# Two layers of group norm, channel attention and local fractal measures: PSUM keeps the differences of the logs, and GpSimd forms eight-row sums and a square

## The chip, the cores and the metric

The kernel runs on eight cores of one Trainium2 chip, each core with one image of the batch of eight. Nothing is exchanged between cores. The metric is the time of one execution in microseconds (us) on the device, that of the slowest core. In the names used here TensorE is PE, VectorE is DVE, ScalarE is ACT, GpSimd is POOL and SyncE is SP.

## The reference

The input x is (8, 128, 128, 256), fp32. Two layers each add their result to their input; each takes the group norm (32 groups of 8 channels) of its input first.

```python
x = x + L0(_gn(x))       # gamma * (v @ softmax(v.T @ v)) + v, v the pixels of an image by 256 channels
x = x + L1(_gn(x))
# L1:
x = (x - xmin) / (xmax - xmin + EPS)                   # over the whole image
measures = stack([_box_sum(x, k) for k in (2, 4, 8, 16)], -1)     # k x k box sums, zero padded
log_m = log(measures + EPS)
alphas = einsum('bhwcs,s->bhwc', log_m, lr_c) / sum(lr_c ** 2)    # slope of log_m over log k
excite = sigmoid(relu(alphas.mean((1, 2)) @ w1 + b1) @ w2 + b2)
sim = (a * b).sum(-1) / (norm(a) * norm(b) + EPS)      # a: log_m less its mean, b: the fitted line
alpha_norm = (alphas - moving_mean) / sqrt(moving_var + BN_EPS) * gamma + beta
return sim * sigmoid(alpha_norm) + (1 - sim) * x * excite
```

## The kernel before

The first stages load the image, form the 256 x 256 Gram matrix on TensorE, work out the softmax and the affine factors of both layers, and write the input of layer 1's box sums into `big` (pixel column w on the partitions; image row and channel along the free dimension). A minimum and a maximum over the image end this part at about 230 us of the span.

The rest is a loop over 32 **units**. Unit u has half f = u // 16 of the channels (128) and chunk n = u % 16 of eight image rows: 128 x 1024 elements. A box sum over rows and columns is made in two steps. VectorE adds rows: `row_pairs` writes sums of two rows into `t2`, `fours` writes sums of four rows into `t4` (a ring of four blocks of eight rows; three rows past the end are in `t4_end`). TensorE adds columns: `box` multiplies a row of `t2` or `t4` (128 columns by 128 channels, as weights) with a band matrix and accumulates in PSUM. Box 0 (size 2) takes one row of `t2` for each image row, box 1 (size 4) one of `t4`, box 2 (size 8) two of `t4`, box 3 (size 16) four of `t4`: 8, 8, 16 and 32 matmuls a unit. There are four regions of PSUM, `first`, `second`, `third_ps` and `fourth`, one for each box, and they are all the PSUM. The four logs are taken by ScalarE (`log`, L534): log 0 into `quad`, log 1 into `third` (both SBUF), logs 2 and 3 in place in PSUM. The region `first` is used twice: when log 0 has read it, eight transposes (`turn`, L440) put the unit's rows of `big` there, channel-major, and ScalarE's `offset` (L540) carries them to SBUF.

VectorE then makes six passes over the logs: d21 (L963, log 2 less log 1), d02 (L968), d30 (L972), and from them the curve (L976, into `quad`), the slope (L977, into `line`) and the rest (L981, into `norm`). Squares of curve, rest and slope are summed to a norm by two DMAs that add in SBUF, issued from GpSimd's queue (L301 and L308). Curve's square is made by VectorE in even units (L983) and by ScalarE in odd ones (L546).

**Order on each engine**, written out by hand:
- TensorE, unit u: box 0, box 1, box 2, first half of box 3, turn, second half of box 3 (in the first unit of a half the turn stands after box 1). Box 2 waits for d02 of the unit before, box 3 for d30 of the unit before.
- ScalarE, step u: log 0, (square of the curve of u - 1), log 1, square of the rest of u - 1, offset, log 2, log 3, and then the tail: `invert` (four activations, unit u - 2: L578, L582, L584, L586) interleaved with the square of the slope and `sigmoid` (four activations, unit u - 1: L557, L565, L567, L569).
- VectorE, step u: similarity of u - 3 (L887), row pairs of u + 1 (L846), product (L891), squared norm of u - 2 (L903), `gated` (L897), fours of u + 1 (L867, or L873 and L874), and the six passes of u.
- GpSimd, step u: first norm DMA of u - 1 (`rest_of_norm`), a DMA that adds to the output in memory (`second_part`, L314), second norm DMA of u - 1 (`whole_norm`).
- SyncE stores the offset rows of each unit to the output.

After the last unit the squeeze and excite gate is worked out and each unit's gated part is added to the output by a DMA (L291).

Of the kernel before, what the change touches and what calls it, by code (L numbers as in the profile page):

```python
# [7 lines left out]
ALU = mybir.AluOpType  # L8
# [8 lines left out]
CH = C // 2  # L17
# [9 lines left out]
FOURS = 4  # L27
# [12 lines left out]

SLOPE = 10.0 * LN2
LINEAR_SCALE = 1.0 / math.sqrt(20.0)
CURVE_SCALE = 1.0 / math.sqrt(6.0)
REST_SCALE = 1.0 / math.sqrt(30.0)
# [23 lines left out]
def mk_conv_preact(nc, xw, xc, gamma, w1, b1, w2, b2, bn_gamma, bn_beta, bn_mean, bn_var, out):  # L68
    with ExitStack() as ctx:  # L69
# [12 lines left out]
        t4 = sb("t4", [W, FOURS * ROWS, CH])  # L82
# [48 lines left out]
        C_EPS, C_TINY, C_GN = range(3)  # L131
# [18 lines left out]
        t2_ready, t4_ready = sem("t2_ready"), sem("t4_ready")  # L150
        boxed = [sem(f"boxed{k}") for k in range(4)]
# [5 lines left out]
        curve_squared = [sem("curve_squared_by_dve"), sem("curve_squared_by_act")]  # L157
# [11 lines left out]
        out_stored = sem("out_stored")  # L169
        dve_done, act_done = sem("dve_done"), sem("act_done")  # L170
# [34 lines left out]
        def four_row(f, r):  # L205

            return t4_end[:, r - H, :] if r >= H else t4[:, r % (FOURS * ROWS), :]

        def units_before_fours(f, b):

            if b == CHUNKS:
                return f * CHUNKS
            if b >= FOURS:
                return f * CHUNKS + b - FOURS + 2
            return f * min(CHUNKS - FOURS + b + 2, CHUNKS)

# [37 lines left out]
        def _(pool):  # L254
            g = nc.gpsimd
            g.memset(x_rows[:, :, C:C + 1], 1.0).then_inc(ones_set, 1)
# [4 lines left out]
            for j, value in enumerate((EPS, TINY, GN_EPS)):  # L261
                g.memset(cst[:, j:j + 1], value).then_inc(pool_const, 1)
            made = 7
# [32 lines left out]

            def rest_of_norm(v):

                pool.wait_ge(curve_squared[v % 2], v // 2 + 1)
# [37 lines left out]
        def _(pe):  # L337
# [81 lines left out]
            def box(u, k, dst, rows=range(ROWS)):  # L419

                f, n = of(u)
                for j in rows:
# [9 lines left out]
                if rows[-1] == ROWS - 1:  # L432
                    ins.then_inc(boxed[k], 1)
# [9 lines left out]
            for u in range(UNITS):  # L443
# [32 lines left out]
        def _(act):  # L476
# [95 lines left out]
            def invert(u, part):  # L572
# [8 lines left out]
                if part == 1:  # L581
                    a.activation(n, n, ACT.Exp, scale=0.5).then_inc(invert_steps, 1)  # L582
                elif part == 2:
                    a.activation(n, n, ACT.Ln, bias=const(C_EPS)).then_inc(invert_steps, 1)  # L584
                else:
                    a.activation(n, n, ACT.Exp, scale=-1.0).then_inc(inv_ready, 1)  # L586
# [10 lines left out]
            for i in range(UNITS + 2):  # L597
# [3 lines left out]
                if 0 <= v < UNITS and v % 2:  # L601
                    square_curve(v)
# [27 lines left out]
        def _(dve):  # L630
# [222 lines left out]
            def fours(u):  # L853

                for f, b, k in blocks_for(u):
                    before = units_before_fours(f, b)
                    if before:
                        dve.wait_ge(boxed[3], before)
# [6 lines left out]
                    at = ROWS * (b % FOURS)  # L865
                    if a:
                        d.tensor_tensor(t4[:, at:at + ROWS, :], t2[:, a:a + ROWS, :], t2[:, a - 2:a + ROWS - 2, :], ALU.add  # L867
                                        ).then_inc(t4_ready, 1)
                        continue
                    if b == 0:  # L870
                        done(d.tensor_copy(t4[:, at:at + 2, :], t2[:, 0:2, :]))
                    else:
                        done(d.tensor_tensor(t4[:, at:at + 2, :], t2[:, 0:2, :], t2[:, 2 * ROWS - 2:2 * ROWS, :], ALU.add))  # L873
                    d.tensor_tensor(t4[:, at + 2:at + ROWS, :], t2[:, 2:ROWS, :], t2[:, 0:ROWS - 2, :], ALU.add  # L874
                                    ).then_inc(t4_ready, 1)

            row_pairs(0)
            fours(0)
            done(d.reciprocal(col[:, INV:INV + 1], col[:, RNG:RNG + 1]))
# [58 lines left out]
            for i in range(UNITS + 3):  # L938
# [21 lines left out]
                if now:  # L960
# [7 lines left out]
                    d.tensor_tensor(no, q, third_ps[:, :], ALU.subtract).then_inc(d02_ready, 1)  # L968
                    dve.wait_ge(logged[3], u + 1)
                    if tail:  # L970
                        dve.wait_ge(product_ready, y + 1)
                    d.tensor_tensor(li, fourth[:, :], q, ALU.subtract).then_inc(d30_ready, 1)  # L972
                    dve.wait_ge(dve_done, d21)
                    dve.wait_ge(d02_ready, u + 1)
                    dve.wait_ge(d30_ready, u + 1)
                    d.scalar_tensor_tensor(q, third, 2.0, no, ALU.mult, ALU.add).then_inc(curve_ready, 1)  # L976
                    d.scalar_tensor_tensor(li, li, 3.0, third, ALU.mult, ALU.add, accum_out=slope[:, u:u + 1]  # L977
                                           ).then_inc(lin_ready, 1)
                    dve.wait_ge(curve_ready, u + 1)
# [15 lines left out]
POOL_CONST = 7 + 1 + 2 * len(SCALES) + 2  # L995
# [23 lines left out]
```

## Time and profile before

| | us |
|---|---|
| median of 3 runs | 867.6 |
| the profiled execution | 868.41 |
| its span on the slowest core (core 0) | 866.7 |
| spans of the eight cores | 856.9 to 866.7 |
| TensorE busy | 697.0 |
| VectorE busy | 585.6 |
| ScalarE busy | 492.9 |
| GpSimd busy | 120.7 |

A run's time is 1.7 us over its span. Busy time is a sum over the whole span, and the loop of units fills only part of it, from about 234 to 740 us; a stretch of the loop has to be asked for by itself to see who is full there. A box matmul shows in the trace as two instructions. An instruction's duration reaches over the start of the next one, so that the distance from start to start is shorter than the duration and is what counts for a chain of instructions on one engine. The clock column is the granted TensorE clock as a share of 2.4 GHz.

### The profile page before, as it was taken

The numbers are of one execution on the slowest core, as the hardware profiler recorded it, in microseconds if no ns is written. First come the engines' busy times: TensorE is split into PE (matmuls) and PEld (weight loads), VectorE is DVE, ScalarE is ACT, GpSimd is POOL, SyncE is SP. The second block draws the span as 40 slices with busy tenths as digits, with TensorE's granted clock in tenths as the row PEclk, the third lists the DMA queues.
The fourth block names the chain that finished last, engine by engine and source line by source line (L and its number), as shares of the span: only waits on it lengthen the run. The fifth ranks groups of instructions, "written<-read, shape, count | busy, mean of one in ns | idle before, by whom it ended". The sixth has DMA issues, their size and how long they took to land.

```text
span 866.7 us, 12902 instructions; the slowest of 8 cores (856.9 to 866.7 us)
## 1 busy us (share of the span) xinstructions
PE 697.0 (80%) x5393; PEld 672.6 (78%) x5393; DVE 585.6 (68%) x771; ACT 492.9 (57%) x503; POOL 120.7 (14%) x152
## 2 busy tenths in 40 slices
PE   6999599999799999999999799999999996000000
PEld 5999488888699999999999699999999995000000
DVE  0000558777756899999998979999999998514000
ACT  0000100000036999999999789999999999724000
POOL 2000000000000111121111111212112121509100
PEclk9999789999799999999999999999999998555555
DMA  7994014443005457767585746676767658899995
GB/s 188 294 276 168 0 49 146 149 151 138 1 25 122 102 120 147 146 137 146 110 171 119 155 97 138 127 154 125 151 127 153 140 125 167 134 174 163 164 164 96
DMA packets 43930, 118.34 MB, mean 137 GB/s; under 512 B 4928, under 2 KB 21344, under 8 KB 41824
## 3 DMA queue, kind: packets, MB, share of 16 engines
q0 software_dynamic: 18432, 67.12, 44.4%
q1 hardware_dynamic: 25440, 50.41, 18.7%
q8 instruction: 42, 0.69, 0.3%
q14 instruction: 16, 0.13, 0.0%
HBM read 33.63 MB, written 50.33 MB: 97 GB/s over the span
## 4 chain that ended last, share of the span: by engine, by line
PE 75%; ACT 5%; issue 5%; POOL 3%; DVE 2%; SPq 1%; DMA 1%; POOLq 1%; ACTq 0%; DVEq 0%
PE region L430 49%; PE region L402 13%; PE region L346 6%; PE region L440 3%; PE region L347 3%; POOL out L291 2%; DMA big<-in_xw 1%; POOLq L69 1%; POOL out L314 1%; ACT logs L534 1%; ACT logs L565 1%; ACT logs L578 1%; SPq L236 0%; ACT logs L584 0%; ACT logs L586 0%
## 5 line engine op out<-in xcount | busy, mean ns | idle before, releaser
L430 PE MATMUL region<-band,t 128*128 128x128 f32 x4008 | 461.4, 277 | 9.6 <-DVE t L846 9.4
L430 PEld LDWEIGHTS region<-band,t 128*128 128x128 f32 x4008 | 456.6, 193 | 10.4 <-DVE t L846 10.0
L534 ACT ACTIVATE logs<-region,col 128x1024 f32<-128x1024 f32 x64 | 68.9, 1101 | 121.8 <-PE region L430 119.8
L402 PE MATMUL region<-t,logs 128*128 128x256 f32 x488 | 105.5, 379 | 0.0
L402 PEld LDWEIGHTS region<-t,logs 128*128 128x128 f32 x488 | 92.7, 190 | 12.6
L534 ACT ACTIVATE region<-region,col 128x1024 f32<-128x1024 f32 x64 | 69.2, 1084 | 34.3 <-PE region L430 34.3
L346 PE MATMUL region<-big 128*128 128x257 f32 x256 | 77.9, 385 | 7.5 <-DMA big<-in_xw 7.5
L301 POOL DMA_DIRECT2D logs<-logs x32 | 28.1, 879 | 242.8 <-ACT logs L551 214.1
L807 DVE CUSTOM_DVE_ANT_0 big<-region,t 128x512 f32<-128x512 f32 x61 | 42.1, 690 | 22.3 <-PE region L402 22.3
L887 DVE TENSOR_TENSOR logs<-logs 128x1024 f32<-128x1024 f32 x32 | 39.1, 1222 | 25.5 <-ACT logs L586 25.5
L347 PEld LDWEIGHTS region<-big 128*128 128x128 f32 x256 | 48.8, 191 | 7.4
L308 POOL DMA_DIRECT2D logs<-logs x32 | 27.6, 861 | 184.9 <-DMA logs<-logs 151.9
L903 DVE TENSOR_TENSOR logs<-logs 128x1024 f32<-128x1024 f32 x32 | 39.0, 1219 | 17.3 <-DMA logs<-logs 17.3
L347 PE MATMUL region<-big 128*128 128x129 f32 x256 | 49.6, 276 | 0.0
L963 DVE TENSOR_TENSOR logs<-region,logs 128x1024 f32<-128x1024 f32 x32 | 39.0, 1219 | 15.0 <-ACT region L534 15.0
L679 DVE COPY logs<-region 128x256 f32<-128x256 f32 x1 | 0.4, 425 | 71.9 <-PE region L347 71.9
L578 ACT ACTIVATE logs<-logs,cst 128x1024 f32<-128x1024 f32 x32 | 36.5, 1140 | 21.2 <-DVE logs L903 21.2
L346 PEld LDWEIGHTS region<-big 128*128 128x128 f32 x256 | 39.2, 194 | 8.0 <-issue 4.2
L497 ACT ACTIVATE logs<-ident,col 128x128 f32<-128x128 f32 x6 | 2.0, 388 | 74.5 <-DVE col L683 74.5
L314 POOL DMA_DIRECT2D out<-logs x32 | 40.7, 1273 | 23.8 <-DVE logs L891 23.8
L796 DVE TENSOR_REDUCE mins<-big 128x1 f32<-128x512 f32 x64 | 43.5, 681 | 0.0
L972 DVE TENSOR_TENSOR logs<-region,logs 128x1024 f32<-128x1024 f32 x32 | 39.0, 1219 | 6.5 <-ACT region L534 6.4
(165 smaller groups left out, 892.8 us busy)
## 6 DMA issues: line engine op xcount, KB each, us to landing
logs<-logs POOLq DMA_DIRECT2D x64, 512.0 KB, 6.2
logs<-in_xc SPq DMA_DIRECT2D x16, 1024.0 KB, 4.8
out<-big SPq DMA_DIRECT2D x32, 512.0 KB, 6.3
out<-logs POOLq DMA_DIRECT2D x32, 512.0 KB, 8.9
out<-big POOLq DMA_DIRECT2D x32, 512.0 KB, 26.6
big<-in_xw SPq DMA_DIRECT2D x15, 1024.0 KB, 14.2
big<-in_xw SPq DMA_DIRECT2D x1, 768.0 KB, 7.8
big<-in_xw SPq DMA_DIRECT2D x1, 256.0 KB, 3.3
```

The lines of the kernel that those rows point to most:

```text
L314: g.dma_start(out_unit[y // CHUNKS, y % CHUNKS], norm[y % NORM_RING], accum_op=ALU.add).then_inc(p_summed[y % NORM_RING], 16)
L346: t.matmul(g_ps[:, 0:C + 1], xr[:, 0:CH], xr[:, :], start=(r == 0), stop=(r == H - 1))
L347: ins = t.matmul(h_ps[:, 0:CH + 1], xr[:, CH:C], xr[:, CH:C + 1], start=(r == 0), stop=(r == H - 1))
L402: ins = t.matmul(by_row[:, :, r, :], xt[:, n % XT_RING, at + r, jh, :], weights[:, jh, :], start=(jh == 0), stop=(jh == 1))
L430: ins = t.matmul(dst[:, j * W:(j + 1) * W], part, band[:, k, :], start=(part is parts[0]), stop=(part is parts[-1]))
L534: a.activation(dst[:, :], src[:, :], ACT.Ln, bias=col[:, EPSR:EPSR + 1]).then_inc(logged[k], 1)
L578: a.activation(n, n, ACT.Ln, bias=const(C_TINY)).then_inc(invert_steps, 1)
L796: done(d.tensor_reduce(mins[:, i:i + 1], h_tile[:, :, i, :], AX_XY, ALU.min))
L807: d.tensor_tensor_reduce(h_tile[:, :, i, :], product_of_tile, shift[:, :, :, :].rearrange("w f r c -> w f (r c)"), 1.0, -HUGE, ALU.add, AL ...
L887: done(d.tensor_tensor(s, s, norm[y % NORM_RING], ALU.mult))
L903: d.tensor_tensor(n, n, simi[v % SIMI_RING], ALU.mult).then_inc(z_ready, 1)
L963: done(d.tensor_tensor(third, third_ps[:, :], third, ALU.subtract))
```

## The change

The diff does four things.

1. The differences d02 and d30 are written in place into PSUM (`third_ps`, `fourth`). Of the six passes four then have one operand in PSUM and one in SBUF. Box 2 of the next unit waits for the last pass (`rest_ready`), box 3 for the slope (`lin_ready`).
2. GpSimd forms sums of eight rows (`eights`) into a new ring `t8` of two blocks; VectorE makes the first two blocks. Box 2 takes one row of `t8` for each image row, box 3 two: 8 and 16 matmuls instead of 16 and 32. `t4` has two blocks instead of four.
3. GpSimd makes the curve's square in every unit (`square_curve`); the scales of the other squares and one epsilon are changed to fit.
4. The turn stands ahead of box 2 in every unit, and box 3 is in one piece.

```diff
@@ gpsimd @@
+            def eights(u):
+
+                for f, b, k in blocks_for(u):
+                    if b == CHUNKS:
+                        continue
+                    before = units_before_ring(f, b)
+                    if before:
+                        pool.wait_ge(boxed[3], before)
+                    pool.wait_ge(t4_ready, k + 1)
+                    a = ROWS * (b % 2)
+                    if a:
+                        g.tensor_tensor(t8[:, a:a + ROWS, :], t4[:, a:a + ROWS, :], t4[:, a - 4:a + ROWS - 4, :], ALU.add
+                                        ).then_inc(t8_ready[1], 1)
+                        continue
...
+                    g.tensor_tensor(t8[:, 4:ROWS, :], t4[:, 4:ROWS, :], t4[:, 0:4, :], ALU.add).then_inc(t8_ready[1], 1)
+
+            def square_curve(u):
+
+                pool.wait_ge(curve_ready, u + 1)
+                q = quad[u % QUAD_RING]
+                g.tensor_tensor(q, q, q, ALU.mult).then_inc(curve_squared, 1)
+
...
                 if y >= 0:
                     second_part(y)
+                if u + 1 < UNITS:
+                    eights(u + 1)
                 if v >= 0:
                     whole_norm(v)
+                square_curve(u)
@@ tensor @@
+                    elif k == 1:
+                        parts = [four_row(f, r + 2)]
+                    elif k == 2:
+                        parts = [eight_row(r + 4)] if r + 4 < H else [four_row(f, q) for q in (r + 4, r) if q < H + PAST]
+                    elif r + 8 < H:
+                        parts = [eight_row(r + 8), eight_row(r)]
                     else:
-                        lags = ((2,), (4, 0), (8, 4, 0, -4))[k - 1]
-                        parts = [four_row(f, r + lag) for lag in lags if 0 <= r + lag < H + PAST]
+                        parts = [four_row(f, q) for q in (r + 8, r + 4) if q < H + PAST] + [eight_row(r)]
...
                 box(u, 1, second)
-                if n == 0:
-                    turn(u)
+                turn(u)
+                pe.wait_ge(t8_ready[0], 2)
                 if u:
-                    pe.wait_ge(d02_ready, u)
+                    pe.wait_ge(t8_ready[1], f * CHUNKS + min(n + 2, CHUNKS) - 2)
+                    pe.wait_ge(rest_ready, u)
                 box(u, 2, third_ps)
                 if u:
-                    pe.wait_ge(d30_ready, u)
-                box(u, 3, fourth, range(ROWS // 2))
-                if n:
-                    turn(u)
-                box(u, 3, fourth, range(ROWS // 2, ROWS))
+                    pe.wait_ge(lin_ready, u)
+                box(u, 3, fourth)
@@ scalar @@
-            def square_curve(u):
-                act.wait_ge(curve_ready, u + 1)
-                q = quad[u % QUAD_RING]
-                a.activation(q, q, ACT.Square, scale=CURVE_SCALE).then_inc(curve_squared[1], 1)
...
-                if 0 <= v < UNITS and v % 2:
-                    square_curve(v)
@@ vector @@
             row_pairs(0)
             fours(0)
+            first_eights()
...
+                    dve.wait_ge(dve_done, d21)
+                    d.tensor_tensor(third_ps[:, :], q, third_ps[:, :], ALU.subtract).then_inc(d02_ready, 1)
+                    dve.wait_ge(logged[3], u + 1)
+                    d.tensor_tensor(fourth[:, :], fourth[:, :], q, ALU.subtract).then_inc(d30_ready, 1)
+                    dve.wait_ge(d02_ready, u + 1)
+                    dve.wait_ge(d30_ready, u + 1)
+                    d.scalar_tensor_tensor(q, third, 2.0, third_ps[:, :], ALU.mult, ALU.add).then_inc(curve_ready, 1)
+                    if tail:
+                        dve.wait_ge(product_ready, y + 1)
+                    d.scalar_tensor_tensor(li, fourth[:, :], 3.0, third, ALU.mult, ALU.add, accum_out=slope[:, u:u + 1]
+                                           ).then_inc(lin_ready, 1)
...
                     dve.wait_ge(lin_ready, u + 1)
-                    d.scalar_tensor_tensor(no, no, 5.0, li, ALU.mult, ALU.add).then_inc(rest_ready, 1)
-                if now and u % 2 == 0:
-                    d.scalar_tensor_tensor(q, q, CURVE_SCALE ** 2, q, ALU.mult, ALU.mult).then_inc(curve_squared[0], 1)
+                    d.scalar_tensor_tensor(no, third_ps[:, :], 5.0, li, ALU.mult, ALU.add).then_inc(rest_ready, 1)
```

The fours of block b now wait for box 1 of the unit two blocks back and for GpSimd's sums of the block before last, where they waited for box 3.

## Rows read from the trace of the kernel before

**Rows 1.** The page's parts 1 and 2: busy time; granted clock in 40 slices.
```profile
PE 697.0 (80%) x5393; PEld 672.6 (78%) x5393; DVE 585.6 (68%) x771; ACT 492.9 (57%) x503; POOL 120.7 (14%) x152
PEclk9999789999799999999999999999999998555555
```

**Rows 2.** Busy time in a window: engines, then clock, DMA share, GB/s.
```profile
404.00:419.20 15.20, 15.20 (x139) 15.20 (x138) 14.96 (x15) 14.10 (x15) 2.62 (x3) 1.00 0.76 156
```

**Rows 3.** Timeline of TensorE, one unit: start, length, engine, line, operation.
```profile
413.59 1.04 PE L440 MATMUL region<-ident,big 128*128 128x128 f32 x8
414.47 14.46 PE L430 MATMUL region<-band,t 128*128 128x128 f32 x128
428.76 1.04 PE L440 MATMUL region<-ident,big 128*128 128x128 f32 x8
```

**Rows 4.** Timeline of ScalarE: logs 3, 0, 0, 3 and a later log 0.
```profile
403.07 1.09 ACT L534 ACTIVATE region<-region,col 128x1024 f32<-128x1024 f32 x1 [0.22 <-PE region L430]
...
412.03 1.10 ACT L534 ACTIVATE logs<-region,col 128x1024 f32<-128x1024 f32 x1
...
427.20 1.10 ACT L534 ACTIVATE logs<-region,col 128x1024 f32<-128x1024 f32 x1
...
433.41 1.09 ACT L534 ACTIVATE region<-region,col 128x1024 f32<-128x1024 f32 x1 [0.15 <-PE region L430]
...
486.73 1.11 ACT L534 ACTIVATE logs<-region,col 128x1024 f32<-128x1024 f32 x1
```

**Rows 5.** Timeline of VectorE, one unit of even number.
```profile
403.88 1.22 DVE L963 TENSOR_TENSOR logs<-region,logs 128x1024 f32<-128x1024 f32 x1
...
411.10 1.22 DVE L983 SCALAR_TENSOR_TENSOR logs<-logs 128x1024 f32<-128x1024 f32 x1
412.24 1.22 DVE L887 TENSOR_TENSOR logs<-logs 128x1024 f32<-128x1024 f32 x1
...
419.11 1.22 DVE L963 TENSOR_TENSOR logs<-region,logs 128x1024 f32<-128x1024 f32 x1
```

**Rows 6.** Timeline of TensorE where it begins after idle time, and its end.
```profile
233.92 6.61 PE L430 MATMUL region<-band,t 128*128 128x128 f32 x32 [6.47 <-DVE t L846]
240.37 1.04 PE L440 MATMUL region<-ident,big 128*128 128x128 f32 x8
241.24 20.71 PE L430 MATMUL region<-band,t 128*128 128x128 f32 x184
...
487.90 1.09 PE L440 MATMUL region<-ident,big 128*128 128x128 f32 x8 [3.21 <-ACT logs L534]
488.83 5.37 PE L430 MATMUL region<-band,t 128*128 128x128 f32 x32
...
725.64 1.06 PE L430 MATMUL region<-band,t 128*128 128x128 f32 x8
```

**Rows 7.** Windows around changes of the granted clock, columns as in rows 2.
```profile
239.50:240.00 0.50, 0.50 (x5) 0.50 (x5) 0.50 (x1) 0.00 (x0) 0.00 (x0) 0.73 0.00 0
...
489.00:492.00 3.00, 3.00 (x16) 3.00 (x16) 3.00 (x3) 2.94 (x3) 0.55 (x1) 0.50 0.00 0
492.00:493.00 1.00, 1.00 (x9) 1.00 (x9) 1.00 (x2) 0.00 (x1) 0.31 (x1) 0.82 0.30 57
...
731.00:732.00 1.00, 0.00 (x0) 0.00 (x0) 1.00 (x2) 1.00 (x2) 0.00 (x0) 0.64 0.80 131
```

**Rows 8.** ScalarE's logs 2 and 3 by line; the first unit's log 3.
```profile
L534 ACT ACTIVATE region<-region,col x64: 1076/1088/1091, 245.0 to 727.0; 128x1024 f32<-128x1024 f32 x64
...
251.27 1.09 ACT L534 ACTIVATE region<-region,col 128x1024 f32<-128x1024 f32 x1 [5.17 <-PE region L430]
```

**Rows 9.** GpSimd's groups by form, and the norm DMAs' issues (page, part 6).
```profile
L272 POOL TENSOR_SCALAR_AFFINE_SELECT band<-band 128x128 f32<-128x128 f32 x4 | 1.2, 292 | 0.3
...
L259 POOL MEMSET band<- 128x512 f32 x1 | 0.5, 530 | 0.0
...
logs<-logs POOLq DMA_DIRECT2D x64, 512.0 KB, 6.2
```

More of the change, by code:

```diff
@@ L26 @@
 EARLY = 3
-FOURS = 4
 PAST = 3
@@ L41 @@
 SLOPE = 10.0 * LN2
[L42 to L44 removed]
+LINEAR_SCALE = math.sqrt(6.0 / 20.0)
+REST_SCALE = math.sqrt(6.0 / 30.0)
+ROOT_EPS = 6.0 * EPS
 TINY = 1e-37
@@ L130, in mk_conv_preact @@
         cst = sb("cst", [128, 4])
-        C_EPS, C_TINY, C_GN = range(3)
+        C_EPS, C_TINY, C_GN, C_ROOT_EPS = range(4)
         gate = sb("gate", [128, 8])
@@ L205, in four_row, with eight_row, units_before_ring, first_fours @@
         def four_row(f, r):
[L207 to L215, printed above, removed]
+            return t4_end[:, r - H, :] if r >= H else t4[:, r % (2 * ROWS), :]
+        def eight_row(r):
+            return t8[:, r % (2 * ROWS), :]
+        def units_before_ring(f, b):
+            return max(f * CHUNKS + b - 1, 0)
+        def first_fours(b):
+            return [(t8[:, 0:4, :], t4[:, 0:4, :], None), (t8[:, 4:8, :], t4[:, 4:8, :], t4[:, 0:4, :])] if b == 0 else [
+                (t8[:, 8:16, :], t4[:, 8:16, :], t4[:, 4:12, :])]
         block = ctx.enter_context(nc.Block())
@@ L260, in _ @@
             g.memset(group[:, :], 1.0 / GROUP).then_inc(pool_const, 1)
-            for j, value in enumerate((EPS, TINY, GN_EPS)):
+            for j, value in enumerate((EPS, TINY, GN_EPS, ROOT_EPS)):
                 g.memset(cst[:, j:j + 1], value).then_inc(pool_const, 1)
-            made = 7
+            made = 8
             pool.wait_ge(pool_const, made)
@@ L295, in _ @@
             g.partition_all_reduce(rr[:, 2:4], rr[:, 0:2], 128, RMAX).then_inc(range_out, 1)
+            def eights(u):
[11 more added lines that the diff above has]
+                        continue
+                    if b == 0:
+                        g.tensor_copy(t8[:, 0:4, :], t4[:, 0:4, :]).then_inc(pool_own, pool_rows.one())
+                    else:
+                        g.tensor_tensor(t8[:, 0:4, :], t4[:, 0:4, :], t4[:, 2 * ROWS - 4:2 * ROWS, :], ALU.add
+                                        ).then_inc(pool_own, pool_rows.one())
+                    g.tensor_tensor(t8[:, 4:ROWS, :], t4[:, 4:ROWS, :], t4[:, 0:4, :], ALU.add).then_inc(t8_ready[1], 1)
[3 more added lines that the diff above has]
+                g.tensor_tensor(q, q, q, ALU.mult).then_inc(curve_squared, 1)
             def rest_of_norm(v):
-                pool.wait_ge(curve_squared[v % 2], v // 2 + 1)
+                pool.wait_ge(curve_squared, v + 1)
                 pool.wait_ge(rest_squared, v + 1)
@@ L417, in _, with box @@
                 tile(i, mix)
-            def box(u, k, dst, rows=range(ROWS)):
+            def box(u, k, dst):
                 f, n = of(u)
-                for j in rows:
+                for j in range(ROWS):
                     r = n * ROWS + j
@@ L431, in box @@
                                        start=(part is parts[0]), stop=(part is parts[-1]))
-                if rows[-1] == ROWS - 1:
-                    ins.then_inc(boxed[k], 1)
+                ins.then_inc(boxed[k], 1)
             def turn(u):
@@ L855, in fours @@
                 for f, b, k in blocks_for(u):
-                    before = units_before_fours(f, b)
-                    if before:
-                        dve.wait_ge(boxed[3], before)
+                    if b < CHUNKS:
+                        before = units_before_ring(f, b)
+                        if before:
+                            dve.wait_ge(boxed[1], before)
+                        if f and b == 1:
+                            dve.wait_ge(boxed[3], before)
+                        if f * CHUNKS + b - (b == 1) > 2:
+                            dve.wait_ge(t8_ready[1], f * CHUNKS + b - (b == 1) - 2)
+                    elif f:
+                        dve.wait_ge(boxed[3], f * CHUNKS)
                     dve.wait_ge(t2_ready, k + 1)
@@ L870, in fours, with first_eights @@
                     if b == 0:
-                        done(d.tensor_copy(t4[:, at:at + 2, :], t2[:, 0:2, :]))
+                        done(d.tensor_copy(t4[:, 0:2, :], t2[:, 0:2, :]))
                     else:
-                        done(d.tensor_tensor(t4[:, at:at + 2, :], t2[:, 0:2, :], t2[:, 2 * ROWS - 2:2 * ROWS, :], ALU.add))
-                    d.tensor_tensor(t4[:, at + 2:at + ROWS, :], t2[:, 2:ROWS, :], t2[:, 0:ROWS - 2, :], ALU.add
+                        done(d.tensor_tensor(t4[:, 0:2, :], t2[:, 0:2, :], t2[:, 2 * ROWS - 2:2 * ROWS, :], ALU.add))
+                    d.tensor_tensor(t4[:, 2:ROWS, :], t2[:, 2:ROWS, :], t2[:, 0:ROWS - 2, :], ALU.add
                                     ).then_inc(t4_ready, 1)
+            def first_eights():
+                for b in range(2):
+                    dve.wait_ge(t4_ready, b + 1)
+                    for dst, one, other in first_fours(b):
+                        ins = d.tensor_copy(dst, one) if other is None else d.tensor_tensor(dst, one, other, ALU.add)
+                        if other is None:
+                            done(ins)
+                    ins.then_inc(t8_ready[0], 1)
             row_pairs(0)
             fours(0)
+            first_eights()
             done(d.reciprocal(col[:, INV:INV + 1], col[:, RNG:RNG + 1]))
```

27 lines of the change are left out of this document (9 added, 18 removed).

## The prediction

> **What bounds the kernel now.** I read the page first. TensorE is busy for 80% of the span at the full clock until its work ends [rows 1], so I asked for the window of one unit in the middle: in 15.2 us TensorE is busy for 15.20, VectorE for 14.96, ScalarE for 14.10, with the granted clock at 1.00 [rows 2]. All three are nearly full, so what matters is the order in which they hand work to each other. A unit (eight image rows of one channel half) passes through this ring: box sums k=0 to 3 on TensorE, four logs on ScalarE, the turn (eight transposes into region `first`), and a tail of eight ScalarE activations for older units.
>
> I next read TensorE's order of time for one unit [rows 3]: turn at 413.59, 128 box instructions without a gap, next turn at 428.76. That is 15.17 us a unit and 14.29/128 = 0.1117 us an instruction (one box matmul shows as two). Then ScalarE's [rows 4]: log 3 starts at 403.07; the tail puts the next unit's log 0 at 412.03, so **log 3 to log 0 takes 8.96 us**. From log 0 (427.20) to the same unit's log 3 (433.41) it is 6.21 us, and that log 3 waits for TensorE. 8.96 + 6.21 = 15.17: the same period seen from ScalarE. In those 6.21 us stand only the turn and the 32 instructions of half of box 3; box 2 and the first half of box 3 have run before the turn, under ScalarE's tail. This placement is what keeps TensorE continuously busy.
>
> **What the change does to each part.**
> - TensorE's work. Box 2 falls from 16 to 8 matmuls, box 3 from 32 to 16, so a unit has 40 box matmuls: 80 x 0.1117 = 8.94 us, with the turn (414.47 - 413.59 = 0.88, taken as 0.9) 9.8 us instead of 15.2. Read alone, this would lift the bound.
> - TensorE's order. The turn is moved ahead of box 2 in every unit, and all of boxes 2 and 3 stands behind it. The turn waits for log 0 of its own unit, since both use region `first`. So nothing of the 24 matmuls of boxes 2 and 3 can run under ScalarE's tail any more, although there is time for it.
> - The new ring, from one log 3 to the next: 8.96 (tail, unchanged); log 0 to the turn 1.17, where the turn did wait for it (486.73 to 487.90) [rows 4, 6]; turn 0.9; boxes 2 and 3, 48 instructions x 0.1117 = 5.36; last matmul to log 3, 433.41 - (428.76 + 0.88 + 32 x 0.1117) = 0.2 [rows 3, 4]. **Sum 16.6 us at full clock, 1.4 more than now.**
> - TensorE's gap. Boxes 0 and 1 of the next unit follow box 3 at once (their rows are formed on VectorE earlier) and end 3.4 us after log 3 starts; the turn comes at 8.96 + 1.17 = 10.1. The gap is 6.7 us, in one piece, in every unit. The trace has shorter gaps ending at half clock: last matmul ended at 726.7, and the clock is down to 0.64 in 731 to 732; after a wait of 3.21 us at 487.90 it is 0.50 from 489 to 492 [rows 6, 7]. So I take it that each turn begins at 1.2 GHz.
> - What that costs. At 488.83, 32 box instructions took 5.37 us; at full clock they take 32 x 0.1117 + about 0.16 for the end of the last = 3.73. Loss 1.6, but there the clock fell after work had begun. From cold, at 233.92, 32 took 6.61: loss 2.9 [rows 6]. A half-clock instruction comes out at 0.218 us (5.37 us less the part after 492.4 at full speed), so each us at half clock loses 0.49 us. How long it stays low: 487.90 to about 492.4 (4.5 us after work began, clock 0.82 in 492 to 493) and 233.92 to about 239.8 (5.9 us; 0.73 in 239.5 to 240) [rows 7]. That gives 2.2 to 2.9; I take 2.6, nearer the second, where the idle time was as long as the new one. It falls on the turn and boxes 2 and 3, all on the path. **Ring 19.2 us** (18.8 to 19.5).
> - ScalarE loses the square of odd units (1.1 us in every second unit, about 0.95 start to start). It stood between log 0 and log 1, in time that log 2 now spends waiting for box 2: nothing gained. If TensorE came first it would give 0.5 us a unit.
> - VectorE. From one L963 to the next is 15.23 us with the square, 1.14 of it the square (411.10 to 412.24), so 14.1 without [rows 5]; the copies kept in PSUM have one more wait on its own result, 0 to 0.4 us. At most 14.5: shorter than the ring. Box 2 of the next unit now waits for the last of the six passes. It ends 1.1 (log 3) + four of six passes (4/6 x 7.22 = 4.8) + 0.3 for waits = 6.2 us after log 3 starts; box 2 can't start before 8.96 + 1.17 + 0.9 = 11.0. Cover 4.8 us at full clock, so I cost this longer hold of PSUM at nothing. Writes into PSUM in place are not in the trace as VectorE passes; L968 with an input from PSUM is like the others. I bound them at 1.2 to 1.6 us (a third more), covered either way.
> - GpSimd, unit by unit: 1,024 elements of eight-row sums (in one or two pieces) and a 1,024-element square. Nearest rows: a memset of 512 elements 0.53 us, so 1.1 below; an affine select of 128 took 0.29, so 8 x 0.29 = 2.3 above [rows 9]. I take 2.3, as it reads an input. In GpSimd's queue the sums stand behind the issue of two DMAs and ahead of the second norm DMA, and wait for box 3 of the unit before (log 3 - 0.2). They end at about log 3 + 2.3; box 2 of the next unit needs them at + 11.0. The square is ready to go at about + 3.8 and ends at + 6.1, ahead of the first norm DMA, whose other wait (square of the rest, after the next log 1) is later still. The DMAs between SBUF rows land in 6.2 us [rows 9]; the norm has two periods and keeps more room than now.
> - Once only. The two first eight-row blocks cost VectorE some 2 us after 236, under boxes 0 and 1 (to 240.4). Box 3 of unit 0 ends sooner: log 3 at 241.24 + 5.36 + 0.2 = 246.8 instead of 251.27 [rows 6, 8]. Unit 1 has no tail yet and waits for the six passes: + 6.2 + 5.6 = 11.9. Unit 2 has half a tail: 5.0 + 1.17 + 0.9 + 5.6 = 12.6. Then the full ring. At the change of half the block sums wait for box 3 of unit 15, inside the same cover.
>
> **Sum.** The last log 3 is at 727.0 now [rows 8]; the profiled run took 868.41, so 141.4 us lie behind it, mostly output DMAs that the change leaves alone. New last log 3: 246.8 + 11.9 + 12.6 + 29 x 19.2 = 828.1. Plus 141.4 = **970 us**. The sum is made against 868.41, 0.1% over the median of 867.6, so it carries over. With 2.2 or 2.9 for the clock it is 958 or 978; start and end of half may add or take 5.
>
> **Rivals.**
> 1. The clock holds in the gap (or returns at once): ring 16.6, last log 3 at 752.7, 894 us. For it: the 3.21 us gap at 487.90 still began at full clock. Against it: 6.7 us is twice that, and every gap this long in the trace was followed by half clock. 11%.
> 2. The clock never returns: 24 x 2 x 0.218 = 10.5 plus a turn of 1.7 give 8.96 + 1.17 + 1.7 + 10.5 + 0.2 = 22.5, 1065 us. Against it: it came back within 6 us of work both times, and a unit has more work than that in one piece. 4%.
> 3. Not slower: the ring does not close through the turn, and the three engines run at their own work, VectorE's 14.5. Place: between log 0 and log 3. It decides if turn and 24 matmuls fit into 5.0 - 0.2 = 4.8 us, that is below 0.08 us an instruction. Then 271.3 + 29 x 14.5 + 141.4 = 833. TensorE would have to be faster with single-part groups than it is anywhere in the trace. 6%.
> 4. GpSimd holds the loop: its passes delay VectorE or box 2. Cover is 4.8 us for VectorE, so at 2.3 us for each of two passes even a full stop for both (4.6) changes nothing; it decides from 2.4 us each. At 4.6 each it would be 4.4 over, 29 x 4.4 = +128, 1098 us. Against it: both passes are due while VectorE works on PSUM or stands idle. 3%.
>
> On rival 4, the Trainium skill (SBUF — State Buffer, "Who interferes with whom") says that a VectorE instruction with two SBUF inputs and a GpSimd instruction reading SBUF lock each other out for the whole instruction. No run here shows it; by that rule the price is the full stop reckoned above, inside the cover, and the sum stays 970. The skill's GPSIMD Engine Reference ("Elementwise — side-by-side cycle accounting") has 4,497 ns for a sum of 2,048 elements; half of it, as an estimate, is 2.2 us a pass.
>
> **Chances.** Forecast 73%, rivals 11, 4, 6 and 3%, and 3% for an end within 2% by a mixture. About 2% is what a measurement can tell from no change. Faster 0.06, same 0.03, slower 0.91. The range goes from 890 (rival 1 with its error) to 985 (the forecast with all terms high), leaving out rivals 2 to 4 and the mixture. The forecast's own range is 950 to 985.
>
> **What will show it.** Right: TensorE busy about 10 us plus the half-clock stretch out of 19.2, one gap of about 6.7 us before each L440, the clock at half in the box instructions behind it; ScalarE waiting for TensorE ahead of logs 2 and 3 (together about 3.5 to 5 us a unit); VectorE idle 4 to 5 us, ended by ScalarE. Wrong: a granted clock near 1.00 in the loop (rival 1), VectorE passes of L887 to L846 stretched while GpSimd works (rival 4), or a turn that doesn't wait for log 0, which would break the ring itself.

## The result and the profile after

The changed kernel is slower: ratio to the kernel before 1.1036, 95% interval 1.0987 to 1.1086. The median of four runs is 970.08 us (956.63 to 981.9). In some runs, two of these four and the profiled one among them, two cores came some 25 us behind the rest; the ratio rests on the runs without that, at 956.1 to 959.5 us, and the rows below are those of core 1 of the profiled run, one of the rest (span 955.0 us).

Busy time of the slowest core (page, part 1) and the spans of core 1 and the slowest core:

```profile
PE 625.8 (64%) x3921; PEld 590.3 (60%) x3921; DVE 578.0 (59%) x758; ACT 484.2 (49%) x487; POOL 255.4 (26%) x230
```
```profile
core 1: 955.0 us, clock 0.796
core 2: 980.2 us, clock 0.771
```

TensorE issues a quarter fewer instructions than in [rows 1], and every engine but GpSimd has a lower share. Nobody is full any more, where all three were in [rows 2]: over two units of the loop, TensorE is busy for 24.4 of 37.5 us, VectorE for 28.5, ScalarE for 28.6, with the granted clock at 0.77 (columns as in [rows 2]):

```profile
454.28:491.82 37.54, 24.41 (x176) 24.02 (x176) 28.45 (x28) 28.58 (x29) 14.01 (x11) 0.77 0.55 112
```

The timeline of one unit on core 1 shows the ring, the chain of waits that leads from one log 3 to the next (start, length, engine, line; L576 is the log, L484 the turn, L475 the boxes, L1032 the last of the six passes, L939 the first of VectorE's next step):

```profile
481.72 1.09 ACT L576 ACTIVATE region<-region,col 128x1024 f32<-128x1024 f32 x1 [2.48 <-PE region L475]
...
486.65 1.23 DVE L1032 SCALAR_TENSOR_TENSOR logs<-region,logs 128x1024 f32<-128x1024 f32 x1
...
490.67 2.10 ACT L576 ACTIVATE logs<-region,col 128x1024 f32<-128x1024 f32 x2
490.80 1.23 DVE L939 TENSOR_TENSOR logs<-logs 128x1024 f32<-128x1024 f32 x1 [2.93 <-ACT logs L623]
...
491.82 1.97 PE L484 MATMUL region<-ident,big 128*128 128x128 f32 x8 [6.57 <-ACT logs L576]
...
493.59 10.53 PE L475 MATMUL region<-band,t 128*128 128x128 f32 x76
...
497.25 1.09 ACT L576 ACTIVATE region<-region,col 128x1024 f32<-128x1024 f32 x1 [2.21 <-PE region L475]
...
501.03 1.09 ACT L576 ACTIVATE region<-region,col 128x1024 f32<-128x1024 f32 x1 [2.69 <-PE region L475]
```

Log 3 at 481.72, log 0 at 490.67 (8.95 later), turn at 491.82 (1.15 later) after a gap of 6.57 us on TensorE, next log 3 at 501.03: 19.31 us. The turn takes 1.77 us from start to start, against 0.88 in [rows 3]. The clock in this unit, and in the one before, whose turn starts at 473.58 (columns as in [rows 2]):

```profile
476.00:477.00 1.00, 1.00 (x6) 1.00 (x6) 1.00 (x2) 0.79 (x1) 0.98 (x2) 0.50 0.00 0
477.00:478.00 1.00, 1.00 (x11) 1.00 (x10) 1.00 (x2) 0.00 (x0) 0.79 (x1) 0.98 0.70 131
```
```profile
491.00:492.00 1.00, 0.17 (x1) 0.18 (x2) 1.00 (x1) 1.00 (x2) 0.00 (x0) 0.50 0.00 0
492.00:495.00 3.00, 3.00 (x15) 3.00 (x16) 2.96 (x6) 2.89 (x3) 0.73 (x2) 0.50 0.02 5
...
497.00:498.00 1.00, 1.00 (x8) 1.00 (x8) 0.00 (x0) 0.75 (x1) 0.00 (x0) 0.74 1.05 250
```

Each turn starts at half clock (1.2 GHz). The full clock is back 3.4 us after the start of the first of these two turns and 5.7 us after that of the second. From log 3 to log 3 the intervals alternate between 18.2 and 19.3 us over nearly the whole loop, 18.77 in the mean from unit 2 on, against 15.2 before; the last log 3 starts at 820.8, against 727.0 in [rows 8].

### The profile page after: what moved, and what is told of

Same layout as the page of the kernel before. It is cut to its first block, busy times and chain, and to the rows that moved or that the text cites. A ratio compares the mean times of both kernels' runs of the same rounds, so it can differ in the third digit from the quotient of the medians.

```text
span 980.2 us, 10044 instructions; the slowest of 8 cores (945.8 to 980.2 us)
## 1 busy us (share of the span) xinstructions
PE 625.8 (64%) x3921; PEld 590.3 (60%) x3921; DVE 578.0 (59%) x758; ACT 484.2 (49%) x487; POOL 255.4 (26%) x230
## 3 DMA queue, kind: packets, MB, share of 16 engines
q1 hardware_dynamic: 25440, 50.41, 17.6%
## 4 chain that ended last, share of the span: by engine, by line
PE 52%; ACT 25%; issue 10%; DVE 3%; POOL 2%; DMA 1%; POOLq 1%; ACTq 0%; SPq 0%; DVEq 0%
PE region L475 22%; PE region L442 12%; PE region L386 7%; PE region L484 6%; PE region L387 3%; ACT logs L615 3%; ACT logs L602 3%; ACT logs L623 3%; ACT logs L576 3%; ACT logs L621 3%; ACT logs L604 3%; ACT logs L619 3%; ACT logs L594 3%; POOL out L301 2%; DMA big<-in_xw 1%
## 5 line engine op out<-in xcount | busy, mean ns | idle before, releaser
L475 PE MATMUL region<-band,t 128*128 128x128 f32 x2536 | 332.7, 298 | 8.3 <-DVE t L881 6.5
L475 PEld LDWEIGHTS region<-band,t 128*128 128x128 f32 x2536 | 331.1, 216 | 8.9 <-DVE t L881 6.9
L484 PE MATMUL region<-ident,big 128*128 128x128 f32 x256 | 60.3, 413 | 193.4 <-ACT logs L576 193.4
L484 PEld LDWEIGHTS region<-ident,big 128*128 128x128 f32 x256 | 48.2, 216 | 199.1 <-ACT logs L576 199.1
L576 ACT ACTIVATE region<-region,col 128x1024 f32<-128x1024 f32 x64 | 69.7, 1088 | 136.8 <-PE region L475 136.7
L576 ACT ACTIVATE logs<-region,col 128x1024 f32<-128x1024 f32 x64 | 67.4, 1100 | 128.9 <-PE region L475 126.9
L939 DVE TENSOR_TENSOR logs<-logs 128x1024 f32<-128x1024 f32 x32 | 39.2, 1225 | 91.7 <-ACT logs L623 91.7
L338 POOL DMA_DIRECT2D logs<-logs x32 | 28.5, 892 | 191.4 <-ACT logs L588 191.4
L332 POOL TENSOR_TENSOR logs<-logs 128x1024 f32<-128x1024 f32 x32 | 69.5, 2172 | 2.9 <-DVE logs L1024 2.9
L387 PEld LDWEIGHTS region<-big 128*128 128x128 f32 x256 | 57.5, 224 | 11.0
L1021 DVE TENSOR_TENSOR region<-region,logs 128x1024 f32<-128x1024 f32 x32 | 39.4, 1232 | 30.4 <-ACT region L576 30.4
L386 PEld LDWEIGHTS region<-big 128*128 128x128 f32 x256 | 46.4, 227 | 6.9 <-issue 3.7
L1015 DVE TENSOR_TENSOR logs<-region,logs 128x1024 f32<-128x1024 f32 x32 | 39.1, 1222 | 18.7 <-ACT region L576 18.7
L318 POOL TENSOR_TENSOR t<-t 128x1024 f32<-128x1024 f32 x15 | 35.4, 2360 | 55.5 <-PE region L475 54.2
L955 DVE TENSOR_TENSOR logs<-logs 128x1024 f32<-128x1024 f32 x32 | 39.0, 1219 | 17.6 <-DMA logs<-logs 17.6
## 6 DMA issues: line engine op xcount, KB each, us to landing
big<-in_xw SPq DMA_DIRECT2D x15, 1024.0 KB, 14.5
```

The source lines that it names most:

```text
L332: g.tensor_tensor(q, q, q, ALU.mult).then_inc(curve_squared, 1)
L386: t.matmul(g_ps[:, 0:C + 1], xr[:, 0:CH], xr[:, :], start=(r == 0), stop=(r == H - 1))
L387: ins = t.matmul(h_ps[:, 0:CH + 1], xr[:, CH:C], xr[:, CH:C + 1], start=(r == 0), stop=(r == H - 1))
L484: ins = t.transpose(first[:, j * W:(j + 1) * W], h_half[:, f, n * ROWS + j, :], ident[:, :])
L576: a.activation(dst[:, :], src[:, :], ACT.Ln, bias=col[:, EPSR:EPSR + 1]).then_inc(logged[k], 1)
L939: done(d.tensor_tensor(s, s, norm[y % NORM_RING], ALU.mult))
```

## The experiments

All ratios are to runs of the kernel before that were measured along with it on the same chip. "Turn inside box 3" is the order of the kernel before.

**1. The move of the turn alone, on the kernel before.**
```diff
-                if n == 0:
-                    turn(u)
+                turn(u)
...
-                box(u, 3, fourth, range(ROWS // 2))
-                if n:
-                    turn(u)
-                box(u, 3, fourth, range(ROWS // 2, ROWS))
+                box(u, 3, fourth)
```


> The kernel before with only the move of the turn: it stands after box 1 in every unit, box 3 in one piece; the sums, the squares and the differences are as before. Ring theory: 48 box matmuls (96 instructions, 10.7 us) behind each turn: 8.96 + 1.17 + 0.9 + 10.7 + 0.2 = 21.9 us at full clock, and 2.2 to 2.9 for the clock after a gap of 6.7 us: 24.6 us a unit, about 1130 us (1100 to 1160); about 1060 without the clock's part. Rival (the move is harmless, GpSimd or PSUM cost the time): within 2% of 868 us.

Measured: ratio 1.2895 (1.2867 to 1.2922), which rests on runs of 1119.9 and 1121.2 us (the median of all four is 1133.3). The ring is there with nothing else of the change: 23.9 us a unit, 0.7 less than expected. Its TensorE rows, one unit:
```profile
399.73 11.89 PE L430 MATMUL region<-band,t 128*128 128x128 f32 x105
418.19 1.97 PE L440 MATMUL region<-ident,big 128*128 128x128 f32 x8 [6.57 <-ACT logs L530]
```
The same gap of 6.57 us, the same slow turn. 23.9 less the 21.9 of the full-clock sum is 2.0 us for the clock.

**2. The gap filled, order untouched.** Matmuls whose results nobody reads stand in TensorE's gap. The first filler waits for the slope (its region is box 3's), the second stands ahead of box 1 and needs no new wait.
```diff
+                if u > 2:
+                    pe.wait_ge(lin_ready, u)
+                    for _ in range(20):
+                        t.matmul(fourth[:, 0:128], ones[:, :], band[:, 0, :], start=True, stop=True)
                 turn(u)
```


> The changed kernel, with the turn where it is, and 20 matmuls of no use (constants into the region of box 3, behind the wait for the slope) in TensorE's gap ahead of each turn from unit 3 on. They end about 9.5 us after log 3 starts, before the turn can start, so they lengthen nothing by themselves. Clock theory: granted clock 1.00 in the loop, period 16.6 us instead of 19.3, time 880 us (870 to 895). Rival (the half clock costs nothing, the chain is long for another reason): period and time stay at 957 us or grow.

Measured: ratio 1.0523 (1.0497 to 1.0548), median 914.4 us, above the range expected. Most intervals are 16.6 us, but every second to fourth is 18.2 or a little more, and those are the ones in which the granted clock falls to half, for 3.4 us each.
```diff
+                if u > 2:
+                    for _ in range(28):
+                        t.matmul(second[:, 0:128], ones[:, :], band[:, 0, :], start=True, stop=True)
                 box(u, 1, second)
```


> The changed kernel, order untouched, with 28 matmuls of no use (constants into the region of box 1, ahead of box 1), which fill the gap from its start, where the first filler left up to 4 us open while it waited for the slope. Ring theory with the clock as the only other term: every interval from log 3 to log 3 is 16.6 us (the first filler's run had 16.6, with 18.2 in every third or fourth), granted clock 1.00, 895 us (888 to 903). Rival (the 18.2 are something else, such as GpSimd's sums of even blocks): the 18.2 stay.

Measured: ratio 1.0343 (1.0316 to 1.037), median 896.6 us. Every interval in the run of full units is 16.6 us (17.7 at the end of each half), and the window over most of the loop has the full clock:
```profile
300.00:750.00 450.00, 441.51 (x3904) 436.05 (x3902) 381.60 (x372) 381.91 (x379) 186.18 (x147) 1.00 0.62 127
```
So 1.4 us a unit of the loss is the order, and the rest, 2.2, is the clock. The first filler left 1.3 to 2.4 us of each gap open while it waited for the slope (4.0 once, at the change of half), and in some units the clock fell there. That is 18 of the 34 us by which it missed its 880; the rest was in the expectation itself, as the prediction's first rival gives 894 us for the same ring of 16.6. More work on TensorE made the changed kernel 6% faster.

**3. The turn put back inside box 3, and behind it.**
```diff
-                turn(u)
+                if n == 0:
+                    turn(u)
...
-                box(u, 3, fourth)
+                box(u, 3, fourth, range(ROWS // 2))
+                if n:
+                    turn(u)
+                box(u, 3, fourth, range(ROWS // 2, ROWS))
```


> The changed kernel with one thing put back: the turn stands between the two halves of box 3 (after box 1 only in the first unit of a half), as in the kernel before. Ring theory: behind log 0 stand only 1.17 + 0.9 + 8 matmuls (1.79) + 0.2 = 4.1 us, less than ScalarE's own five activations, so the ring through the turn opens; the period falls to the work of VectorE and ScalarE, about 14.5 us, the clock stays near 1.00 in the loop, and the time is about 830 us (825 to 850), faster than both kernels. Rival (the longer hold of PSUM or GpSimd's passes hold the loop): the time stays above 900 us whatever the turn's place.

Measured: ratio 1.0542 (1.0523 to 1.0561), median 916.0 us. **This missed by 86 us**, and the rival won: 17.06 us a unit. With the turn behind the whole of box 3:

> The changed kernel with the turn behind the whole of box 3. Ring theory: no matmul stands between the turn and log 3; period again that of VectorE and ScalarE, about 14.5 us, 830 us (825 to 850), within 1% of the run with the turn inside box 3. Rival: PSUM region 'first' is then free later, box 0 of the next unit waits for the offset, and the loop is 1 us a unit (30 us) slower than with the turn inside box 3.

Measured: ratio 1.105 (1.1026 to 1.1074), median 961.0 us, 5% slower than with the turn inside box 3. This missed as well. TensorE's rows of one unit (L484 is the turn):
```profile
400.52 8.55 PE L475 MATMUL region<-band,t 128*128 128x128 f32 x48 [4.76 <-DVE logs L1035]
408.91 1.04 PE L484 MATMUL region<-ident,big 128*128 128x128 f32 x8
411.34 3.81 PE L475 MATMUL region<-band,t 128*128 128x128 f32 x32 [1.39 <-ACT big L585]
```
Eight more matmuls stand ahead of the turn, which starts 8.4 us after box 2 instead of 6.1. The rival's wait is there too (box 0 of the next unit stands 1.39 us until the offset is done), but the next unit's boxes 0 and 1 end at 415.15 and its log 0 starts at 421.03, behind ScalarE's tail, so that wait is not on the path. The timeline of the run with the turn inside box 3 says why neither reached 830 us (L1037 is the last pass, L485 the turn, L587 the offset, L581 logs 2 and 3, L1020 the first pass):
```profile
405.64 1.23 DVE L1037 SCALAR_TENSOR_TENSOR logs<-region,logs 128x1024 f32<-128x1024 f32 x1
...
407.01 6.24 PE L475 MATMUL region<-band,t 128*128 128x128 f32 x32 [4.59 <-DVE logs L1037]
...
413.09 1.04 PE L485 MATMUL region<-ident,big 128*128 128x128 f32 x8
...
414.16 1.21 ACT L587 ACTIVATE big<-region,col 128x1024 f32<-128x1024 f32 x1 [2.97 <-PE region L485]
...
415.27 2.08 ACT L581 ACTIVATE region<-region,col 128x1024 f32<-128x1024 f32 x2
...
416.45 1.22 DVE L1020 TENSOR_TENSOR logs<-region,logs 128x1024 f32<-128x1024 f32 x1 [1.15 <-ACT region L581]
```
A second ring: box 2 waits for the last pass, because the differences still stand in its region; 32 instructions then take 6.1 us instead of 3.6, after a gap of 4.59 us, with the granted clock at 0.50 from 407 to 410 and at 0.65 from 410 to 413; turn, offset and log 2 follow, and the six passes end 17.06 us after those of the unit before.

**4. That ring with its gap filled.** As in the second filler, 10 matmuls ahead of box 1.

> The run with the turn inside box 3, and 10 matmuls of no use (constants into the region of box 1, ahead of box 1) to keep TensorE at work in its gap. The trace of that run closes its ring of 17.06 us like this: last pass of a unit, 32 instructions at half clock (6.2), turn, offset, log 2, the six passes. Theory: 2.5 us of it is the clock, so with the gap filled the ring is 14.6 us, the granted clock near 1.00 and the time 840 us (830 to 855), faster than the kernel before. Rival (GpSimd's passes or the writes into PSUM hold VectorE): period stays at 16 us or more, over 885 us.

As a time this is open: no ratio with an interval came out of it, and the profiled execution took 885.7 us against a median of 867.3 before, which is outside the expected range and just inside the rival's. Its intervals tell more: 14.6 us in nine of 31, 16.3 to 17.6 in most others. 14.6 is the ring expected at full clock, and the rival has no interval under 16, so that part holds; but with ten matmuls gaps of 2.4 to 3.2 us remain ahead of box 2, and the clock still falls in most units. The expected time was missed.

**5. The hold of PSUM alone, on the kernel before.**
```diff
-                    pe.wait_ge(d02_ready, u)
+                    pe.wait_ge(rest_ready, u)
...
-                    pe.wait_ge(d30_ready, u)
+                    pe.wait_ge(lin_ready, u)
```
and the six passes as in the change.

> The kernel before with only the differences kept in PSUM: box 2 waits for the last pass, box 3 for the slope; turn, sums and squares as before. Theory: the ring from the last pass over box 2 (16 matmuls, 3.57), half of box 3 (3.57), turn (0.9), offset, log 2 (2.3) and the six passes (7.4) is 17.9 to 18.2 us, gap on TensorE 3 us; 955 us (940 to 975). Rival (the hold is hidden under ScalarE's tail, as it is in the changed kernel, where box 2 waits for the turn): within 2% of 868 us.

Measured: ratio 1.1396 (1.1373 to 1.142), median 987.9 us, 33 more than expected. Intervals are 18.15 us, as expected of the ring, or about 19.8. There is a gap of 2.7 us or more ahead of box 2 in nearly every unit, and the intervals of 19.8 are those with a stretch of 3.4 us at half clock behind it. The mean is 19.2, and 29 x 1.05 us are 30 of the 33 us.

**6. The differences back in SBUF; sums and square stay on GpSimd, turn inside box 3.**

> The run with the turn inside box 3, and the differences written to SBUF as in the kernel before (boxes 2 and 3 wait for d02 and d30 again); GpSimd's sums and square stay. Theory of the hold: box 2 starts right behind box 1, no long gap before it, period 14.5 to 14.8 us by the work of VectorE and ScalarE, 840 us (830 to 855). Rival (two SBUF inputs of the passes for slope and rest against GpSimd's square, each shut out by the other): those passes stretch by up to 2.2 us where the square runs beside them, period 16 to 16.8 us, 880 to 905 us.

Measured: ratio 0.9945 (0.9927 to 0.9964), median 862.0 us. Both the expected range and the rival's were missed: box 2 no longer waits for the last pass, but the period is 15.65 us, nearer to the rival's 16 than to 14.8, and the rival's mechanism is in the trace (L332 is the square on GpSimd, L1033 the pass for the curve, L1034 for the slope, L1038 for the rest):
```profile
414.79 1.23 DVE L1033 SCALAR_TENSOR_TENSOR logs<-logs 128x1024 f32<-128x1024 f32 x1
...
415.94 1.22 DVE L1034 SCALAR_TENSOR_TENSOR logs<-logs 128x1024 f32<-128x1024 f32 x1
416.11 2.80 POOL L332 TENSOR_TENSOR logs<-logs 128x1024 f32<-128x1024 f32 x1 [1.51 <-DVE logs L1033]
...
417.27 2.72 DVE L1038 SCALAR_TENSOR_TENSOR logs<-logs 128x1024 f32<-128x1024 f32 x1
```
The square is 0.9 us longer than in experiment 3, with the differences in PSUM (1.88), about the time until the slope's pass ends; the pass for the rest is 1.5 us longer than its 1.22 and ends 1.08 us after the square. VectorE is busy for 147.6 of the 150 us from 330 to 480.

**7. The square taken back to VectorE and ScalarE, and d30 alone kept in PSUM.** Both start from experiment 6.
```diff
-                square_curve(u)
...
+                if now and u % 2 == 0:
+                    d.scalar_tensor_tensor(q, q, 1.0, q, ALU.mult, ALU.mult).then_inc(curve_squared[0], 1)
```
(in odd units an activation behind log 0)

> The run with the differences in SBUF, and the curve's square back on VectorE (even units) and ScalarE (odd units): what is left of the change is GpSimd's eight-row sums. In the run with the square on GpSimd the pass for the rest takes 2.72 us instead of 1.22 and the square 2.80 instead of 1.88, and VectorE has no idle time. Lock theory: without the square that pass is 1.22 again, VectorE's work is 14.2 plus half a square, 14.9 us a unit against 15.65; 31 x 0.75 = 23 us less than 862: 838 us (830 to 845). Rival (the long pass is a wait on its own result or on a DMA): the pass stays at 2.7 us, and with the square added the time is 870 us or more.

Measured: ratio 0.9624 (0.9603 to 0.9645), median 835.4 us, as expected, and **with the next variant the fastest kernel**. Its pass for the rest and its busy time in the loop:
```profile
L1038 DVE SCALAR_TENSOR_TENSOR logs<-logs 128x1024 f32<-128x1024 f32 x9 | 11.0, 1225 | 0.9
```
```profile
330.00:480.00 150.00, 112.01 (x902) 105.93 (x903) 147.51 (x147) 148.06 (x149) 51.83 (x47) 0.98 0.72 145
```
VectorE and ScalarE are both full; TensorE is not. The other variant (the slope's pass reads `fourth`, and box 3 waits for it):
```diff
-                    d.tensor_tensor(li, fourth[:, :], q, ALU.subtract).then_inc(d30_ready, 1)
+                    d.tensor_tensor(fourth[:, :], fourth[:, :], q, ALU.subtract).then_inc(d30_ready, 1)
```


> The run with the differences in SBUF, but with d30 kept in PSUM, so that the pass for the slope has one SBUF input and only the pass for the rest has two; the square stays on GpSimd. Lock theory: the square starts beside the pass for the slope without waiting for it, ends 0.6 to 0.9 us after that pass, and holds the pass for the rest that long: 1.9 to 2.1 us instead of 2.72, GpSimd's square 1.9 to 2.3 instead of 2.80, period 15.0 instead of 15.65, 843 us (838 to 852). Rival (any GpSimd pass beside VectorE's SBUF passes slows both in proportion): the pass keeps 2.7 us, 862 us.

Measured: ratio 0.9637 (0.9613 to 0.966), median 836.1 us, a little faster than expected; intervals 14.7 and 14.8.
```profile
L332 POOL TENSOR_TENSOR logs<-logs 128x1024 f32<-128x1024 f32 x9 | 16.9, 1883 | 12.1 <-DVE logs L1031 12.1
...
L1038 DVE SCALAR_TENSOR_TENSOR logs<-logs 128x1024 f32<-128x1024 f32 x9 | 16.3, 1814 | 0.9
```
```profile
407.87 1.88 POOL L332 TENSOR_TENSOR logs<-logs 128x1024 f32<-128x1024 f32 x1 [1.52 <-DVE logs L1031]
...
409.02 1.81 DVE L1038 SCALAR_TENSOR_TENSOR logs<-logs 128x1024 f32<-128x1024 f32 x1
```
With one SBUF input in the slope's pass GpSimd's square is 1.88 us again, and the pass for the rest 1.81. In both kernels that pass lasts as long as the square has still to run (1.64 us in experiment 6, 0.73 here) and 1.08 us more. One operand moved changed the length of two instructions on two engines.

**8. The changed kernel without GpSimd's square.**

> The changed kernel, turn ahead of box 2, with the curve's square back on VectorE (even units) and ScalarE (odd units). Ring theory: the ring through the turn has room on both engines, so the time stays within 1% of 957 us. Rival (GpSimd's square and its lock cost the changed kernel time): 20 us or more faster, below 937.

Measured: ratio 1.1047 (1.1019 to 1.1074), median 958.4 us. Where the ring through the turn holds the loop, the square costs nothing on either engine.

The parts, added in this order, by these ratios: sums of eight rows on GpSimd 0.962; the square added 0.995; both differences in PSUM on top of it 1.054; the turn moved ahead of box 2 as well 1.104. The steps depend on the order: alone on the kernel before, the differences in PSUM give 1.140 and the move of the turn 1.290. The one part that gains is the one that takes matmuls away.

## Why the prediction came out as it did

- *What bounds the kernel now*, three engines nearly full and the order of their handing over: borne out. Taking a third of TensorE's matmuls away gave 3.8% once nothing else was added, and then VectorE and ScalarE were full.
- *The new ring through the turn*: borne out, and by the one-part run on the kernel before as well. Its terms: tail 8.96, measured 8.95; log 0 to the turn 1.17, measured 1.15; sum at full clock 16.6, measured 16.6 with the gap filled. From log 3 of unit 0 to that of unit 1 it was 11.87 us, forecast 11.9.
- *TensorE's gap* of 6.7 us: measured 6.57. The clock was at half at each turn.
- *What that costs*: **this term was mis-sized.** I took 2.6 us a unit, from the row with the long idle time ahead; it measured 2.17 (18.77 - 16.6). The half clock lasts 3.4 and 5.7 us from the turn's start in turn, 1.6 and 2.7 us of loss, and I had taken one value for all units, from two rows (4.5 and 5.9 us). Over 29 units that is 12.5 us too many. Against it, the first log 3 of core 1 came 3.3 us later than in the sum (243.8 to 250.7 on the six cores that were not behind), and unit 2 took 14.55 us instead of 12.6: its turn already had a gap of 2.89 us ahead and 3.4 us of half clock behind it, for which the sum had nothing. So the last log 3 was 7 us ahead (820.8 against 828.1).
- *The 141.4 us behind the last log 3*, which I said the change leaves alone: measured 134.3 to the end of the span and 1.7 around it, 136.0. That is the second step that missed, by 5.4 us. The end did not get shorter: 141.4 was that of core 0 before, the longest of the eight (139.7 to the end of the span). On the other seven it was 133.9 to 136.8, on core 5 for one:
```profile
L534 ACT ACTIVATE region<-region,col x64: 1079/1090/1098, 243.4 to 725.4; 128x1024 f32<-128x1024 f32 x64
```
Its span is 861.5 us, so 136.1 lie behind its last log 3. Why core 0 took longer stays open.
- The two larger errors, of the clock and of the end, have one sign, so the runs on which the ratio rests (956.1 to 959.5 us) lie 10.5 to 14 us under the 970 forecast. That the median of all four is 970.08 is luck and says nothing for the sum.
- *The longer hold of PSUM, costed at nothing*: right for this kernel. The last pass ends 6.16 us after log 3 starts (6.2 forecast), 5.7 us before box 2 starts. But I named only the cover and not what the hold costs without it. Experiment 3 found it: 17.06 us a unit, more than the kernel before. In my expectations for that experiment I repeated the omission and was 86 us off.
- *The passes that write into PSUM in place*, bounded at 1.2 to 1.6 us: 1.23.
- *GpSimd's passes*, 2.3 us taken: 2.36 for the sums, 2.17 for the square. Rival 4 didn't come, and the passes lay as its counter-argument had them: GpSimd worked while VectorE stood in passes with one SBUF operand or idle. The last pass, L1032, takes 1.23 us like the others.
- *Rival 3*, the three engines at their own work, 14.5 us: excluded by the ring as argued (turn and 24 matmuls are 56 instructions, so its condition is 4.8/56 = 0.086 us each and not 0.08, which changes nothing at 0.1117); with the turn inside box 3, the differences in SBUF and the square off GpSimd (experiment 7) it is what happened, at 14.7 us.

On the lock: experiment 6 has the pass for the rest at 2.72 us and the square at 2.80 where the passes for the slope and the rest read two operands from SBUF, and experiment 7 has them at 1.81 and 1.88 with one operand moved to PSUM. The Trainium skill (SBUF — State Buffer, "Who interferes with whom") says that a VectorE instruction with two SBUF inputs contends with a GpSimd instruction that reads SBUF, and that the ports they share are an exclusive lock. The trace agrees: the pass ends 1.08 us behind the square in both kernels, so that it got on only when the square was done, and without the square it takes 1.22. In the prediction I took that rule as a full stop of both passes, 4.6 us; where it did bite, in experiment 6, it cost the pass 1.5, because the stop lasted only for what was left of the square. The skill's GPSIMD Engine Reference ("Elementwise — side-by-side cycle accounting") led to an estimate of 2.2 us for a sum of 1,024 elements; measured are 2.36 and, with the same tensor on both inputs, 1.88 where nothing held it up.

## What to carry to other kernels

When an engine is given less work, check what it waits for at each place of its order: here a third of TensorE's matmuls went, but moving one wait ahead of the remaining ones put all those behind it on the path, and the idle time halved their clock as well. A buffer that is held longer has a price that shows only once the wait in front of it goes; work it out even where it is covered. And work given to GpSimd that reads SBUF is best run beside VectorE passes with at most one SBUF input: beside passes with two, both engines stood here, GpSimd for 0.9 us and VectorE for 1.5.

## What the runs showed of the hardware

- Useless matmuls paid: 28 a unit took the changed kernel from 957 to 897 us, by the granted clock alone (0.77 to 0.83 in windows of 100 us of the loop without them, 1.00 with them).
- After the same gap of 6.57 us the half clock lasted about 3.4 or 5.7 us from the turn's start, alternating from unit to unit through the loop (4.6 once, at the change of half).
- The square of a tensor on GpSimd took 1.88 us in some units and about 2.2 in others, with the same instruction and no VectorE pass with two SBUF inputs beside it. The longer ones are those that start while GpSimd is still issuing the second norm DMA (L345), by 0.3 us, as in nearly every unit of the changed kernel; where the issue has ended, as in the kernel with the turn inside box 3, it is 1.88. The second filler's run has both kinds:
```profile
427.80 0.88 POOL L345 DMA_DIRECT2D logs<-logs  x1 [1.76 <-DMA logs<-logs]
428.41 2.20 POOL L332 TENSOR_TENSOR logs<-logs 128x1024 f32<-128x1024 f32 x1
...
443.61 0.88 POOL L345 DMA_DIRECT2D logs<-logs  x1 [0.83 <-ACT logs L597]
444.76 1.88 POOL L332 TENSOR_TENSOR logs<-logs 128x1024 f32<-128x1024 f32 x1 [0.27 <-DVE logs L1027]
```
